# Routing table of a mixture-of-experts layer: token numbers scattered to DRAM in place of products of one-hots

## The chip, the cores and the metric

The kernel runs on 1 core of one Trainium2 chip. The metric is the device time in microseconds (us), from the first to the last instruction of a launch and a little around it. Before the change the median of 3 runs is 1421.68 us (1418.47 to 1430.12).

## The reference

One decoder layer on x of shape (4, 512, 512) in float32, the four batches being independent up to the experts:

```python
x = layernorm(x + causal_self_attention(x))       # 16 heads of 32, with a layernorm before the projections
x = layernorm(x + causal_attention(x, ctx, ctx))  # no projections; masked scores are -10000
x = layernorm(x + moe(x))
# moe: the (4 * 512) tokens, 64 experts, 8 per token, at most 512 // 2 = 256 tokens per expert
logits = xf @ router_weight;  probs = softmax(logits);  topw, topi = top_k(probs, 8)
order = argsort(flat_e);  pos = place of each choice within its expert;  valid = pos < 256
xe[expert, pos] = xf[token]
ye = down(silu(gate(xe)) * up(xe));   out[token] += ye[expert, pos] * weight
```

So each of 2048 tokens has 8 choices, and every choice has a place in one of 64 x 256 = 16384 slots. The experts need for each slot the number of the token in it. That list is the subject here.

## The kernel before, in words

There are three phases with a barrier between them. The **attention phase** does both attentions, the layernorms, the router and the list of slots for all four batches, from the start to about 823 us. The **expert phase** goes through the 64 experts (to about 1381 us): POOL gathers an expert's 256 rows with two indirect DMAs (L1369), PE multiplies, and POOL adds the results into DRAM with two more (L1377). The **final phase** does the last layernorm.

In the attention phase the work is cut into 32 units: a batch, an attention (0 or 1) and a group of four heads. Each unit goes through steps: `k`, `q`, `S` (scores, L839), `max` and `turn` (row maxima), `T` (transposed scores, L869; ACT takes the exponential at L1013; POOL clears the masked corner with affine_select at L725), `pv` (L887), `sum` and `denom` (L896), `out` (ACT L1019), and for attention 1 `tail`, `back`, `divide`. Per batch there are `stat2`, `norm2`, `x2T`, `lg` (router logits), `logits` (top 8), `places` (where in its expert each choice lies) and then the slots. `timeline()` gives every step a position in time plus a value of the table SHIFT, sorts, and every engine walks that one list, `STEPS`, and does its own part of each step. So each engine runs in program order, and semaphores are the only link between engines. Small PSUM results all go through one bank, `misc`, which each next user may fill only when the last one has been read.

The slots before: `places` leaves for each token's 8 choices a slot number, split into `row8` (slot // 128) and `col8` (slot % 128). A batch has 8 `slot` parts of 4 choices. For each part DVE writes a 128 x 512 tile of ones where the row matches (L1258), then four 128 x 128 tiles that hold the token's number plus one where the column matches (L1262); PE multiplies the four pairs into `misc` (L953); and DVE adds the product to `slot_ids` (L1272, `collect`). For batches 0 to 2 the two tiles lie in the two `tmp` buffers that `xT`, `k`, `q` and `x2T` also use, and each part is collected by itself; for the last batch, when the probabilities' buffers are free, all eight parts have room and are summed in PSUM. At the very end L1275 and L1278 put padding numbers into empty slots and write `slots`, the index list of the experts' gathers.

Of the kernel before, what the change touches and what calls it, by code (L numbers as in the profile page):

```python
# [21 lines left out]
F32 = mybir.dt.float32  # L22
F32R = mybir.dt.float32r
BF16 = mybir.dt.bfloat16
I32 = mybir.dt.int32
# [4 lines left out]
P = 128  # L30
# [45 lines left out]
def slot_start(n):  # L76
# [48 lines left out]
    ('load_ctx', 0): -70.4673, ('load_ctx', 0, 'b0'): -3.0623, ('load_ctx', 0, 'bl'): 30.0652, ('load_wo', '*'): 25.5092,  # L125
    ('load_wo', 0): -9.9576, ('load_wo', 0, 'b0'): -23.2911, ('load_wo', 0, 'bl'): -11.5974, ('load_wv', '*'): 88.3788,
    ('load_wv', 0): -74.7685, ('load_wv', 0, 'bl'): -8.9774, ('load_x', '*'): -35.023, ('load_x', 0): 33.9147,
    ('load_x', 0, 'b0'): -447.0775, ('load_x', 0, 'bl'): -4.9196, ('logits', '*'): -2.6681, ('logits', 0): 11.7498,
    ('logits', 0, 'b0'): 1.2653, ('logits', 0, 'bl'): 197.2776, ('max', 0, 0): 19.0212, ('max', 0, 0, 0): -18.2149,
    ('max', 0, 0, 0, 'b0'): -97.2051, ('max', 0, 0, 1): -23.8952, ('max', 0, 0, 1, 'b0'): -73.0723, ('max', 0, 0, 2): -23.2774,  # L130
    ('max', 0, 0, 2, 'b0'): -45.3154, ('max', 0, 0, 3): -24.733, ('max', 0, 0, 3, 'b0'): -37.1448, ('max', 1, 0): 14.0951,
    ('max', 1, 0, 0): -16.7669, ('max', 1, 0, 0, 'bl'): 7.3818, ('max', 1, 0, 1): -16.8616, ('max', 1, 0, 1, 'bl'): 22.8993,
    ('max', 1, 0, 2): -26.7387, ('max', 1, 0, 2, 'bl'): 28.1569, ('max', 1, 0, 3): -23.3298, ('max', 1, 0, 3, 'bl'): 57.7503,
    ('norm', 0, 0): -1.7793, ('norm', 0, 0, 0): 4.4909, ('norm', 0, 0, 0, 'b0'): -23.649, ('norm', 0, 0, 1): 3.0915,
    ('norm', 0, 0, 1, 'b0'): -25.0674, ('norm', 0, 0, 2): 2.5944, ('norm', 0, 0, 2, 'b0'): -17.9555, ('norm', 0, 0, 3): -4.4791,
# [71 lines left out]
def shift(kind, n, i):  # L207
# [7 lines left out]
    elif kind in ("slot", "collect"):  # L215
# [1457 lines left out]
```

## Time and profile before

| | us |
|---|---|
| median of 3 runs | 1421.68 |
| profiled execution, its own time | 1424.08 |
| its span, first to last instruction | 1422.4 |
| mean granted TensorE clock | 0.946 |

The profile is of one execution. Busy times are of instructions alone; a wait is put down to the instruction that released it. Matmuls are pipelined and their ends are modelled, so that a group of matmuls is best measured from its own start to the start of the next. A float32 matmul leaves two records.

### The profile page before, as it was taken

How to read it: one execution, taken by the hardware profiler on the slowest of the kernel's cores; microseconds unless marked ns; L12 is line 12 of the kernel's file. 1: busy time of each engine (PE TensorE's matmuls, PEld its weight loads, DVE VectorE, ACT ScalarE, POOL GpSimd, SP SyncE). 2: the span in 40 equal slices, each digit the busy share in tenths (PEclk: the TensorE clock that was granted, in tenths of full speed). 3: DMA queues.
4: the chain of work that ended last, by engine and by line, in shares of the span. 5: the costliest groups of instructions: out<-in, count | busy, mean ns of one | idle time of the engine just before them, and what ended most of it. 6: DMA issues, size and time to landing. Idle time of an engine off the chain costs nothing. (4 is left out here: it accounts for less than half of the span.)

```text
span 1422.4 us, 27732 instructions
## 1 busy us (share of the span) xinstructions
PE 1212.6 (85%) x10992; PEld 938.4 (66%) x10992; DVE 1022.6 (72%) x1768; ACT 741.4 (52%) x1094; POOL 654.6 (46%) x671
## 2 busy tenths in 40 slices
PE   4998999999988999988876559999999999999930
PEld 3655665666655666555554459888888889888820
DVE  5667657885688865897877557777777777777727
ACT  4353445453444534544351047777777777777720
POOL 4032124532244322244234037777776778766635
PEclk9999999999999999999997579999999999999975
DMA  7414020111031111110100159999999999999968
GB/s 254 168 59 148 1 90 2 61 61 61 12 113 60 61 60 61 35 31 2 60 5 9 55 206 266 280 273 279 286 274 282 285 274 296 269 280 270 269 109 303
DMA packets 91183, 212.24 MB, mean 149 GB/s; under 512 B 13744, under 2 KB 25008, under 8 KB 88752
## 3 DMA queue, kind: packets, MB, share of 16 engines
q1 hardware_dynamic: 62384, 139.16, 29.5%
q0 software_dynamic: 28672, 71.32, 21.2%
q8 instruction: 88, 1.44, 0.4%
q14 instruction: 39, 0.32, 0.1%
HBM read 153.76 MB, written 56.69 MB: 148 GB/s over the span
## 5 line engine op out<-in xcount | busy, mean ns | idle before, releaser
L1377 POOL DMA_INDIRECT residual_sum<-y,slots x128 | 242.6, 1896 | 121.8 <-ACT y L1489 102.3
L725 POOL TENSOR_SCALAR_AFFINE_SELECT p<-p 128x256 f32<-128x256 f32 x256 | 128.1, 518 | 352.8 <-ACT p L1013 349.4
L1403 PE MATMUL ps_gu<-exT_hi,gu_hi 128*128 128x256 f32 x768 | 224.6, 293 | 0.0
L1112 DVE TENSOR_REDUCE neg_max<-pair 128x2 f32<-128x1024 f32 (+3 forms) x256 | 195.1, 816 | 35.3 <-PE pair L847 34.6
L1403 PE MATMUL ps_gu<-exT_hi,gu_lo 128*128 128x256 f32 x768 | 219.3, 286 | 0.0
L1403 PE MATMUL ps_gu<-exT_lo,gu_hi 128*128 128x256 f32 x768 | 219.1, 285 | 0.0
L1013 ACT ACTIVATE p<-pair 128x1024 f32<-128x1024 f32 (+1 forms) x192 | 158.7, 879 | 104.6 <-PE pair L869 103.9
L1517 DVE TENSOR_TENSOR gu_lo<-gu,gu_hi 128x1536 fp32r<-128x1536 f32 x64 | 112.6, 1759 | 121.7 <-ACT gu_hi L1452 121.7
L1369 POOL DMA_INDIRECT xe<-x_and_gates,slots x128 | 142.3, 1112 | 41.0 <-issue 27.9
L1403 PEld LDWEIGHTS ps_gu<-exT_hi,gu_hi 128*128 128x128 f32 x768 | 150.2, 196 | 0.1
L1403 PEld LDWEIGHTS ps_gu<-exT_lo,gu_hi 128*128 128x128 f32 x768 | 149.3, 194 | 0.0
L1403 PEld LDWEIGHTS ps_gu<-exT_hi,gu_lo 128*128 128x128 f32 x768 | 148.9, 194 | 0.0
L1452 ACT ACTIVATE gu_hi<-gu 128x1536 fp32r<-128x1536 f32 x64 | 95.0, 1485 | 64.0 <-DMA gu<-in_gate_up 63.7
L1397 PE MATMUL ps_x<-eident,xe 128*128 128x128 f32 x512 | 78.2, 298 | 40.5 <-DVE exT_lo L1527 24.7
L1397 PEld LDWEIGHTS ps_x<-eident,xe 128*128 128x128 f32 x512 | 69.3, 211 | 58.8 <-issue 34.7
L1431 PE MATMUL ps_y<-dn_hi,h_hi 128*128 128x512 f32 x256 | 101.3, 396 | 2.0 <-DVE h_lo L1545 2.0
L1431 PE MATMUL ps_y<-dn_hi,h_lo 128*128 128x512 f32 x256 | 100.8, 394 | 0.0
L887 PE MATMUL o_bank<-p,vals 128*32 128x512 f32 (+3 forms) x1024 | 88.1, 444 | 1.2 <-POOL p L725 1.2
L1527 DVE TENSOR_TENSOR exT_lo<-ps_x,exT_hi 128x1024 fp32r<-128x1024 f32 x64 | 78.4, 1224 | 7.1 <-ACT exT_hi L1466 5.1
L1489 ACT ACTIVATE y<-ps_y,gate_col 128x512 f32<-128x512 f32 x128 | 79.9, 675 | 4.5 <-PE ps_y L1431 4.5
L1481 ACT ACTIVATE h_hi<-h 128x512 fp32r<-128x512 f32 x64 | 40.5, 632 | 77.9 <-DVE h L1539 77.5
L1466 ACT ACTIVATE exT_hi<-ps_x 128x1024 fp32r<-128x1024 f32 x64 | 64.8, 1012 | 6.6 <-PE ps_x L1397 6.6
(216 smaller groups left out, 2773.7 us busy)
## 6 DMA issues: line engine op xcount, KB each, us to landing
gu<-in_gate_up SPq DMA_DIRECT2D x64, 768.0 KB, 8.0
dn<-in_down SPq DMA_DIRECT2D x64, 256.0 KB, 4.2
dn<-in_down SPq DMA_DIRECT2D x64, 128.0 KB, 5.6
w_hi_vo<-wv_wo_halves SPq DMA_DIRECT2D x7, 1024.0 KB, 4.8
w_lo_vo<-wv_wo_halves SPq DMA_DIRECT2D x7, 1024.0 KB, 7.9
xn<-in_x SPq DMA_DIRECT2D x4, 1024.0 KB, 5.2
x<-in_x SPq DMA_DIRECT2D x4, 1024.0 KB, 10.7
residual_sum<-zeros SPq DMA_DIRECT2D x16, 256.0 KB, 5.3
```

The source lines that it names most:

```text
L725: last = pool.affine_select(out=corner, in_=corner, compare_op=ALU.is_ge, fill=0.0, base=0, pattern=[[0, 2], [1, P]], channel_multiplier=-1)
L887: last = nc.tensor.matmul(o_bank[j * DH:(j + 1) * DH, S - width:S], v[:, kb, head * DH:(head + 1) * DH], probs[i][n % 2][:, j, at:at + wid ...
L1013: act.activation(probs[i][n % 2][:, heads(h), :], pair_of("T", n, i, h)[:, :, 0:width], ACT.Exp, scale=SCALE).then_inc(exped, 1)
L1112: last = dve.tensor_reduce(neg_max[n % 2][:, qi, heads(h)], pair_of("S", n, i, h)[:, :, at:at + width], AX.X, ALU.max, negate=True)
L1369: pool.indirect_dma_start(xe[i][:, t, :], None, xg, bass.IndirectOffsetOnAxis(ap=slots[:, e, t:t + 1], axis=0)).then_inc(gathered[i], 16)
L1377: pool.indirect_dma_start(acc[e % 2], bass.IndirectOffsetOnAxis(ap=slots[:, e, t:t + 1], axis=0), y[e % 2][:, t, :], None, compute_op=ALU. ...
L1397: last = nc.tensor.transpose(ps_x[:, c, t * P:(t + 1) * P], xe[e % 4][:, t, c:D:NC_], ident[:, :])
L1403: last = nc.tensor.matmul(dst, s, m, start=(n == 0), stop=(n == len(ops) - 1))
L1431: last = nc.tensor.matmul(ps_y[:, t, :], s, m, start=(n == 0), stop=(n == len(ops) - 1))
L1452: act.activation(gu_hi[i][:, :, :], gu[i][:, :, :], ACT.Copy).then_inc(gu_hi_done, 1)
L1489: last = act.activation(y[e % 2][:, t, :], ps_y[:, t, :], ACT.Identity, scale=gate_col[e % 4][:, t, :])
L1517: dve.tensor_tensor(gu_lo[i][:, :, :], gu[i][:, :, :], gu_hi[i][:, :, :], ALU.subtract).then_inc(gu_lo_done, 1)
```

## The change

For batches 0 to 2 nothing is multiplied any more. `places` ends with one list of slot numbers per token and choice, `slot8` (a choice beyond its expert's 256 gets 65536 added and is dropped by the bounds check). POOL then issues 32 indirect DMAs a batch, the step `scatter`: each takes one choice of 128 tokens and writes the 128 token numbers, 4 bytes each, to their slots in `token_table`, a zeroed array in DRAM. After the last of the 96 has landed, SP reads the table back into `slot_ids` (step `load_table`), and the last batch's product, which stays as it was, is added to it. `tmp` has four users instead of five. The table SHIFT has been written anew, so that all other steps stand in a somewhat different order too (749 steps are common to both).

```diff
 SHIFT = {
-    ('S', 0, 0): 3.2873, ('S', 0, 0, 0): -6.211, ('S', 0, 0, 0, 'b0'): -107.8262, ('S', 0, 0, 1): -12.9126,
...
-        for n in range(SLOT_PARTS):
-            put(b3 + 54.0 + (2.5 if b + 1 < B else 0.6) * n, "slot", b, n)
-            if b + 1 < B or n == SLOT_PARTS - 1:
-                put(b3 + 54.05 + (2.5 if b + 1 < B else 0.6) * n, "collect", b, n)
+        if b + 1 < B:
+            for n in range(NT * TOPK):
+                put(b3 + 54.0 + 0.8 * n, "scatter", b, n)
+        else:
+            for n in range(SLOT_PARTS):
+                put(b3 + 54.0 + 0.6 * n, "slot", b, n)
+            put(b3 + 59.0, "collect", b, SLOT_PARTS - 1)
+        if b + 2 == B:
+            put(b3 + 80.0, "load_table", b)
...
+        table = nc.dram_tensor("token_table", [SLOTS, 1], F32).ap()
...
+        slot8 = sb("slot8", [P, NT, TOPK], I32)
...
+                elif kind == "load_table":
+                    sp.wait_ge(tokens_stored, (B - 1) * 16 * NT * TOPK)
+                    sp.dma_start(slot_ids[:, :], table.rearrange("(p n) a -> p (n a)", p=P)).then_inc(table_loaded, 16)
...
+                sp.dma_start(table.rearrange("(p n) a -> p (n a)", p=P), zeros[:, :]).then_inc(init_stored, 16)
...
+                elif kind == "scatter":
+                    t, j = i // TOPK, i % TOPK
+                    if i == 0:
+                        pool.wait_ge(init_stored, INIT_STORES)
+                        pool.wait_ge(routed, n + 1)
+                    pool.indirect_dma_start(
+                        table, bass.IndirectOffsetOnAxis(ap=slot8[:, t, j:j + 1], axis=0), ids_all[:, n * NT + t:n * NT + t + 1], None,
+                        bounds_check=SLOTS - 1, oob_is_err=False).then_inc(tokens_stored, 16)
...
+                    if n + 1 < B:
+                        dve.tensor_scalar(row8[:, :, :], key8[:, :, :], 0.0, 65536.0, ALU.is_equal, ALU.mult)
+                        dve.drain()
+                        if n:
+                            dve.wait_ge(tokens_stored, n * (16 * NT * TOPK))
+                        dve.scalar_tensor_tensor(out=slot8[:, :, :], in0=key8[:, :, :], scalar=-1.0, in1=row8[:, :, :],
+                                                 op0=ALU.add, op1=ALU.add).then_inc(routed, 1)
+                        return
...
                 elif kind == "collect":
-                    if n + 1 < B or i == SLOT_PARTS - 1:
-                        wait_misc(dve, ("slot", n, i if n + 1 < B else 0))
...
+                    wait_misc(dve, ("slot", n, 0))
+                    dve.wait_ge(table_loaded, 16)
+                    dve.tensor_tensor(slot_ids[:, :], slot_ids[:, :], misc[:, 0:P], ALU.add).then_inc(slot_read, 1)
```

Three places show how the order moves. The first is PE near the end of the last batch, before the change: `T`, `pv` and `denom` of the last unit, and among them the slot parts of batch 2 (L953).

```order
L869 MATMUL pair<-maxT,pick 128x384 x4
L869 MATMUL pair<-part_q_hi,part_k_hi 128x128 x4
L869 MATMUL pair<-part_q_lo,part_k_hi 128x128 x4
L869 MATMUL pair<-part_q_hi,part_k_lo 128x128 x4
L869 MATMUL pair<-maxT,pick 128x128 x4
L953 MATMUL misc<-tmp 128x128 x4
L869 MATMUL pair<-part_q_hi,part_k_hi 128x256 x4
```

After the change the same place, in the new line numbers (`T` is L890), has no product; the 24 groups of four L953 matmuls on `tmp` are gone from PE, and the last batch's own on `p` stay.

```order
L890 MATMUL pair<-maxT,pick 128x384 x4
L890 MATMUL pair<-part_q_hi,part_k_hi 128x128 x4
L890 MATMUL pair<-part_q_lo,part_k_hi 128x128 x4
L890 MATMUL pair<-part_q_hi,part_k_lo 128x128 x4
L890 MATMUL pair<-maxT,pick 128x128 x4
L908 MATMUL o_bank<-p_0,vals 32x384 x4
```

The second place is POOL while batch 1 is scattered and batch 2 begins, after the change (L738 are the selects, L749 and L751 `tail`, L768 the scatters): up to four scatters stand between two groups of selects, and once eight, which also wait for `routed`. Before the change the selects follow each other there without anything between them but the steps `tail` and `divide`.

```order
L738 AFFINE_SELECT p_0<-p_0 128x2x128 x4
L768 DMA token_table<-ids_all,slot 16384x1 x2
L738 AFFINE_SELECT p<-p 128x2x128 x2
L768 DMA token_table<-ids_all,slot 16384x1 x2
L738 AFFINE_SELECT p_1<-p_1 128x2x128 x2
L768 DMA token_table<-ids_all,slot 16384x1 x4
L749 TENSOR_TENSOR e_cnt<-e_mask,behind 128x16
L751 TENSOR_TENSOR tail<-suffix,e_mask 128x512
L738 AFFINE_SELECT p_1<-p_1 128x2x128 x4
L749 TENSOR_TENSOR e_cnt<-e_mask,behind 128x16
L751 TENSOR_TENSOR tail<-suffix,e_mask 128x512
L768 DMA token_table<-ids_all,slot 16384x1 x8
```

The third is the end of POOL's part of the phase, after the change: the last `divide`, the inverse deviation of the last batch's `stat2`, then the last 24 scatters of batch 2, then the barrier. Before the change the barrier followed the inverse deviation at once.

```order
L758 TENSOR_TENSOR tail<-tail,rden 128x512
L762 TENSOR_TENSOR x_1<-x_1,tail 128x4x128
L704 TENSOR_SCALAR var<-mv 128x4
L706 TENSOR_TENSOR rstd<-var,power 128x4
L768 DMA token_table<-ids_all,slot 16384x1 x24
L345 UNCONDITIONAL_BRANCH
```

## Rows read from the trace of the kernel before

**Rows 1.** Busy time of each engine by stage; window, then engines, granted clock, DMA.
```profile
core 0: us, PE busy (x) PEld busy (x) DVE busy (x) ACT busy (x) POOL busy (x), PEclk, DMA share, GB/s
120.00:398.00 278.00, 260.95 (x2768) 173.39 (x2766) 191.74 (x348) 130.90 (x197) 79.56 (x127) 0.99 0.17 59
398.00:763.00 365.00, 323.45 (x3680) 213.47 (x3680) 290.93 (x569) 161.98 (x247) 128.62 (x195) 0.97 0.12 42
763.00:823.00 60.00, 31.00 (x175) 26.04 (x166) 37.99 (x119) 4.05 (x9) 8.25 (x9) 0.63 0.11 38
823.00:1381.00 558.00, 502.39 (x3456) 461.58 (x3456) 399.32 (x576) 393.30 (x577) 385.35 (x258) 0.96 0.97 264
```

**Rows 2.** Groups of instructions, 398 to 763 us: busy, mean ns | idle before, releasers.
```profile
L725 POOL TENSOR_SCALAR_AFFINE_SELECT p<-p 128x256 f32<-128x256 f32 x134 | 67.3, 519 | 150.8 <-ACT p L1013 149.1
L1262 DVE TENSOR_SCALAR tmp<-counting,col,ids_all 128x128 f32<-128x128 f32 x84 | 36.1, 490 | 0.0
L953 PE MATMUL misc<-tmp 128*128 128x128 f32 x168 | 25.2, 296 | 18.8 <-DVE tmp L1262 14.3 <-DVE denT L1146 4.5
L1258 DVE TENSOR_TENSOR tmp<-counting,row 128x512 f32<-128x512 f32 x22 | 15.4, 700 | 0.2
```

**Rows 3.** Timeline of PE, one slot part and its successor: start, duration, instruction.
```profile
442.56 1.16 PE L953 MATMUL misc<-tmp 128*128 128x128 f32 x8 [1.27 <-DVE denT L1146]
443.65 1.50 PE L887 MATMUL o_bank<-p,vals 128*32 128x384 f32 x24
```

**Rows 4.** Timeline of POOL, the selects that this L887 needs.
```profile
435.06 1.86 POOL L725 TENSOR_SCALAR_AFFINE_SELECT p<-p 128x256 f32<-128x256 f32 x4 [1.49 <-ACT p L1013]
```

**Rows 5.** Timeline of ACT: `out` of batches 0, 1 and 2, attention 1, group 1.
```profile
210.41 0.59 ACT L1019 ACTIVATE outT<-o_bank 128x512 f32<-128x512 f32 x1
...
378.92 0.59 ACT L1019 ACTIVATE outT<-o_bank 128x512 f32<-128x512 f32 x1
...
568.59 0.59 ACT L1019 ACTIVATE outT<-o_bank 128x512 f32<-128x512 f32 x1
```

**Rows 6.** The two long stretches of low clock within the stage, as windows.
```profile
413.40:420.20 6.80, 6.12 (x60) 4.04 (x62) 3.78 (x8) 3.48 (x5) 2.77 (x4) 0.50 0.01 2
642.10:648.90 6.80, 4.88 (x18) 3.87 (x22) 2.23 (x6) 0.00 (x0) 1.43 (x3) 0.50 0.01 2
```

**Rows 7.** Timelines of ACT and PE around the last unit's end.
```profile
763.72 0.60 ACT L1023 ACTIVATE denT<-misc 128x512 f32<-128x512 f32 x1 [0.91 <-PE misc L896]
...
766.97 1.13 PE L953 MATMUL misc<-tmp 128*128 128x128 f32 x8 [3.32 <-DVE tmp L1262]
...
781.44 1.12 PE L781 MATMUL misc<-ident,x 128*128 128x128 f32 x4 [0.45 <-DVE slot_ids L1272]
```

**Rows 8.** Timelines of POOL and DVE: last inverse deviation, and the last collect.
```profile
777.20 1.47 POOL L693 TENSOR_TENSOR rstd<-var,power 128x4 f32<-128x4 f32 x1
...
821.41 0.29 DVE L1272 TENSOR_TENSOR slot_ids<-slot_ids,misc 128x128 f32<-128x128 f32 x1 [1.32 <-PE misc L953]
```

**Rows 9.** POOL's indirect DMAs by line: ns min/median/max; then the gathers' landing.
```profile
L1369 POOL DMA_INDIRECT xe<-x_and_gates,slots x128: 946/1021/2476, 823.9 to 1336.6; - x128
...
L1377 POOL DMA_INDIRECT residual_sum<-y,slots x128: 1557/1622/3147, 854.4 to 1369.6; - x128
...
DMA to landing us min/median/max: 4.7/6.1/8.2
```

**Rows 10.** Timelines of POOL and DVE: gathers and DVE beside each other.
```profile
826.70 0.95 POOL L1369 DMA_INDIRECT xe<-x_and_gates,slots  x1 [0.30 <-issue]
...
829.21 2.04 POOL L1369 DMA_INDIRECT xe<-x_and_gates,slots  x1 [0.30 <-issue]
...
828.67 1.76 DVE L1517 TENSOR_TENSOR gu_lo<-gu,gu_hi 128x1536 fp32r<-128x1536 f32 x1 [6.22 <-ACT gu_hi L1452]
```

**Rows 11.** DMA issues: count, KB each, median us to landing.
```profile
residual_sum<-zeros SPq DMA_DIRECT2D x16, 64.0 KB, 2.5
...
gcol<-in_L_attn_ln_g SPq DMA_DIRECT2D x1, 2.0 KB, 5.2
```

More of the change, by code:

```diff
@@ new lines @@
+    ('back', 1, 0, 0): -6.903, ('back', 1, 0, 0, 'bl'): 58.4383, ('back', 1, 0, 1): -5.679, ('back', 1, 0, 1, 'bl'): 89.8757,
+    ('back', 1, 0, 2): -18.8986, ('back', 1, 0, 2, 'bl'): 109.1237, ('back', 1, 0, 3): -18.7928, ('back', 1, 0, 3, 'bl'): 127.6784,
+    ('blocks', '*'): -87.9319, ('blocks', 0): 72.5749, ('blocks', 0, 'b0'): -19.7595, ('blocks', 0, 'bl'): 2.648,
+    ('denom', 0, 0): -6.0534, ('denom', 0, 0, 0): 8.6321, ('denom', 0, 0, 0, 'b0'): -58.6914, ('denom', 0, 0, 1): 6.7549,
+    ('denom', 0, 0, 1, 'b0'): -26.9151, ('denom', 0, 0, 2): 1.0248, ('denom', 0, 0, 2, 'b0'): -19.7096, ('denom', 0, 0, 3): -4.1235,
@@ new lines @@
+    ('out', 1, 0, 2): 5.9788, ('out', 1, 0, 2, 'bl'): 94.1378, ('out', 1, 0, 3): 6.2432, ('out', 1, 0, 3, 'bl'): 104.0551,
+    ('places', '*'): 40.2368, ('places', 0): -17.0683, ('places', 0, 'b0'): -10.2432, ('places', 0, 'bl'): 267.4391,
+    ('projA', '*'): -8.7427, ('projA', 0): 1.3381, ('projA', 0, 'b0'): -4.5636, ('projA', 0, 'bl'): -1.7267, ('projA', 1): 6.4406,
+    ('projA', 1, 'b0'): -2.2391, ('projA', 1, 'bl'): -2.5265, ('projB', '*'): -9.6221, ('projB', 0): 3.5335,
+    ('projB', 0, 'b0'): -2.3858, ('projB', 0, 'bl'): -3.1807, ('projB', 1): 7.208, ('projB', 1, 'b0'): 1.7382,
[18 rows of a table added]
@@ new lines @@
+    ('residual', '*'): 226.5621, ('residual', 0): -222.906, ('residual', 0, 'b0'): -223.9624, ('residual', 0, 'bl'): -2.491,
+    ('scatter', 0): 50.73, ('scatter', 0, 0): -17.0722, ('scatter', 0, 1): -14.5414, ('scatter', 0, 2): -3.0538,
+    ('scatter', 0, 3): -1.0241, ('scatter', 0, 4): 1.7681, ('scatter', 0, 5): 13.887, ('scatter', 0, 6): 27.4808,
+    ('scatter', 0, 7): 32.6143, ('scatter', 1): 30.6315, ('scatter', 1, 0): -5.9563, ('scatter', 1, 1): -5.9691,
+    ('scatter', 1, 2): -4.188, ('scatter', 1, 3): -0.9814, ('scatter', 1, 4): 9.4215, ('scatter', 1, 5): 29.8256,
@@ new lines @@
+    ('scatter', 1, 6): 35.3812, ('scatter', 1, 7): 56.8231, ('scatter', 2): 211.9319, ('scatter', 2, 0): -179.29,
+    ('scatter', 2, 1): -174.4584, ('scatter', 2, 2): -27.8296, ('scatter', 2, 3): 37.8865, ('scatter', 2, 4): 64.4623,
+    ('scatter', 2, 5): 77.2026, ('scatter', 2, 6): 83.1787, ('scatter', 2, 7): 97.7836, ('slot', 3): 517.5193,
+    ('slot', 3, 0): -150.5926, ('slot', 3, 1): -114.3342, ('slot', 3, 2): -95.3764, ('slot', 3, 3): -85.9834, ('slot', 3, 4): 33.6167,
+    ('slot', 3, 5): 143.5963, ('slot', 3, 6): 182.1594, ('slot', 3, 7): 321.5881, ('stat2', '*'): 44.4853, ('stat2', 0): -50.1691,
@@ new lines @@
+    ('stat2', 0, 'b0'): 0.5508, ('stat2', 0, 'bl'): 129.5224, ('store_w', 0): -8.4501, ('suffix', '*'): 2.7154,
+    ('suffix', 0): -9.0246, ('suffix', 0, 'b0'): -5.0819, ('suffix', 0, 'bl'): 15.065, ('suffix', 1): -5.7279,
+    ('suffix', 1, 'b0'): -10.2415, ('suffix', 1, 'bl'): 13.6794, ('suffix', 2): 7.4083, ('suffix', 2, 'b0'): -22.0502,
+    ('suffix', 2, 'bl'): 1.7445, ('suffix', 3): 9.7987, ('suffix', 3, 'b0'): 6.4124, ('suffix', 3, 'bl'): 15.0181,
+    ('sum', 0, 0): 9.2226, ('sum', 0, 0, 0): -8.6747, ('sum', 0, 0, 0, 'b0'): -72.7952, ('sum', 0, 0, 1): -6.5251,
@@ new lines @@
+    ('sum', 0, 0, 1, 'b0'): -26.3621, ('sum', 0, 0, 2): -10.4493, ('sum', 0, 0, 2, 'b0'): -24.9297, ('sum', 0, 0, 3): -18.2964,
+    ('sum', 0, 0, 3, 'b0'): -13.0189, ('sum', 1, 0): 21.1242, ('sum', 1, 0, 0): -21.963, ('sum', 1, 0, 0, 'bl'): 38.1088,
+    ('sum', 1, 0, 1): -15.7372, ('sum', 1, 0, 1, 'bl'): 51.9917, ('sum', 1, 0, 2): -28.8022, ('sum', 1, 0, 2, 'bl'): 73.536,
+    ('sum', 1, 0, 3): -30.0328, ('sum', 1, 0, 3, 'bl'): 118.9435, ('tail', 1, 0): 54.8459, ('tail', 1, 0, 0): -36.3562,
+    ('tail', 1, 0, 0, 'bl'): 30.6626, ('tail', 1, 0, 1): -40.3342, ('tail', 1, 0, 1, 'bl'): 28.5785, ('tail', 1, 0, 2): -64.5975,
@@ L214, in shift @@
         keys = [(kind, i)]
+    elif kind == "scatter":
+        keys = [("scatter", n), ("scatter", n, i // 4)]
     elif kind in ("slot", "collect"):
@@ L307 @@
 MISC = {s: n for n, s in enumerate(s for s in STEPS if s[0] in
-        ("turn", "denom", "k", "q", "xT", "v", "x2T", "lg", "places", "suffix", "slot") and (s[0] != "slot" or s[1] + 1 < B or s[2] == 0))}
+        ("turn", "denom", "k", "q", "xT", "v", "x2T", "lg", "places", "suffix", "slot") and (s[0] != "slot" or s[2] == 0))}
 MISC_ORDER = list(MISC)
-TMP = {use: n for n, use in enumerate(use for s in STEPS if s[0] in ("xT", "k", "q", "x2T") or (s[0] == "slot" and s[1] + 1 < B)
-                                      for use in ([s + (0,), s + (1,)] if s[0] == "slot" else [s]))}
+TMP = {s: n for n, s in enumerate(s for s in STEPS if s[0] in ("xT", "k", "q", "x2T"))}
 TMP_ORDER = list(TMP)
@@ L486, in attention_phase @@
         gates_ready = sem("gates_ready")
+        routed = sem("routed")
+        tokens_stored = sem("tokens_stored")
+        table_loaded = sem("table_loaded")
         matched = sem("matched")
@@ L548, in pair_of, with one_hots @@
             return pair[PAIR[kind, n, i, h] % PAIRS]
-        def one_hots(b, i):
-            if b + 1 < B:
-                rows, cols = (tmp[TMP["slot", b, i, which] % 2][:, :] for which in range(2))
-            else:
-                home = (p0[0], p0[1], p13[0], p13[1])[i // 2][:, :, :].rearrange("p j n -> p (j n)")
-                at = i % 2 * 2 * S
-                rows, cols = home[:, at:at + S], home[:, at + S:at + 2 * S]
-            return [half.rearrange("p (k n) -> p k n", n=P) for half in (rows, cols)]
+        def one_hots(i):
+            home = (p0[0], p0[1], p13[0], p13[1])[i // 2][:, :, :].rearrange("p j n -> p (j n)")
+            at = i % 2 * 2 * S
+            return [home[:, lo:lo + S].rearrange("p (k n) -> p k n", n=P) for lo in (at, at + S)]
         def heads(h):
@@ L947, in do @@
                 elif kind == "slot":
-                    last_batch = n + 1 == B
-                    bank = misc if last_batch and i else take_misc(step)
-                    pe.wait_ge(matched, n * SLOT_PARTS + i + 1)
-                    rows, cols = one_hots(n, i)
+                    bank = misc if i else take_misc(step)
+                    pe.wait_ge(matched, i + 1)
+                    rows, cols = one_hots(i)
                     for k in range(CHOICES):
-                        last = nc.tensor.matmul(bank[:, 0:P], rows[:, k, :], cols[:, k, :], start=(k == 0 and not (last_batch and i)),
-                                                stop=(k == CHOICES - 1 and (not last_batch or i == SLOT_PARTS - 1)))
-                    if not last_batch or i == SLOT_PARTS - 1:
+                        last = nc.tensor.matmul(bank[:, 0:P], rows[:, k, :], cols[:, k, :], start=(i == 0 and k == 0),
+                                                stop=(i == SLOT_PARTS - 1 and k == CHOICES - 1))
+                    if i == SLOT_PARTS - 1:
                         last.then_inc(misc_filled, 1)
@@ L1252, in do @@
                 elif kind == "slot":
-                    if n + 1 < B:
-                        for which in range(2):
-                            wait_tmp(dve, step + (which,))
-                    rows, cols = one_hots(n, i)
+                    rows, cols = one_hots(i)
                     t, first = i * CHOICES // TOPK, i * CHOICES % TOPK
```

110 lines of the change are left out of this document (37 added, 73 removed), and 132 rows, old and new, of the table SHIFT.

## The prediction, written before the changed kernel ran

> **What bounds the kernel now.** I read the stages first: in each window the engine that is busy for nearly all of it bounds it. From 398 to 763 us, where the slot parts of batches 0 to 2 stand, PE is busy for 323.45 of 365.00 us (89%), DVE for 290.93 (80%), POOL for 128.62 (35%) [rows 1]. From 120 to 398 us, before any slot, PE is busy for 260.95 of 278.00 (94%). So PE's program sets the pace and the slots make holes in it. From 763 to 823 us no engine is full (PE 31.00 of 60.00): a chain. The expert phase (PE 502.39 of 558.00) starts when `slots` is written and only shifts.
>
> The groups come next [rows 2]: they say what each removed instruction costs and what PE waits for ahead of it. L953 has 168 records here, eight to a part, so 21 of the 24 parts; ahead of them PE idles 18.8 us, 14.3 of it for L1262. A second measure is one period of the units: `out` of the same unit of batches 0, 1 and 2 lies at 210.41, 378.92 and 568.59 [rows 5], so 168.5 us without a slot and 189.7 with eight parts: 21.2 us more for much the same other work.
>
> **The change part by part**, against the profiled run's own time, 1424.08 us; its span is 1422.4, the median of the three runs 1421.68, that is 2.4 lower.
>
> 1. *Products.* From one part's start to its successor's is 443.65 - 442.56 = 1.09 us [rows 3]. 21 x 1.09 = 22.9 us come off PE, which is full there: -22.9.
> 2. *PE's idle time ahead of them*, 18.8 us [rows 2]. All of it goes if the next work is ready, none if another operand is late instead. The 94% of the earlier stage is nearer to all: I take four fifths, -15.
> 3. *Clock.* The 6.8 us from 413.40 and from 642.10 ran at a granted 0.50 (1.2 GHz) with PE busy 6.12 and 4.88 us [rows 6]; both follow waits for a slot part. At 2.4 GHz that work takes half: at most -5.5, at least 0 if the clock falls elsewhere. I take -4.
> 4. *The end of the last unit.* ACT has the denominators at 763.72 + 0.60 = 764.32, but PE stands before a slot part until 766.97 and then runs it for about 1 us, and only then come the transposes of `back`: 3.6 us late. The first x2T transposes wait 0.45 us for the slot sum [rows 7]. -4.
>
> Together -45.9. The period gives an upper bound for 1 to 3: 21 / 8 x 21.2 = 55.7 in place of 41.9 (other users of `misc` and `tmp` wait too).
>
> 5. *DVE* loses 84 small tiles and 22 large ones, 36.1 + 15.4 = 51.5 us of 290.93 [rows 2]. It bounds nothing here; what its lateness cost PE is in 2. Its two new operations on 128 x 32 replace four such: nothing.
> 6. *Scatters amid the units*, 72 of the 96. The price on POOL is not in this trace. The nearest rows are the gather, 1.02 us, and the accumulating scatter, 1.62 us [rows 9], each with 0.30 us before the next [rows 10]: 1.32 to 1.92. I take 1.32, since like the gather it only copies. 72 x 1.32 = 95 us on POOL beside 128.62, over some 320 us: 70%, so POOL does not bound. But it is in order, and a group of four (5.3 us) now stands ahead of selects that PE needs. The selects of one unit end at 435.06 + 1.86 = 436.92 and PE uses them at 443.65 [rows 3, 4]: 6.7 us of cover, so most groups fit. Where they don't I allow 4 us in all; the ends are 0 and, at 1.92 (7.7 us a group, 138 us in all, 83% of POOL), 25 us: 18 groups with 1 to 1.5 us each.
> 7. *The new wait on DVE.* `places` of batches 1 and 2 waits until all earlier scatters have landed. For batch 1 they are long past; for batch 2 the last four stand just ahead on POOL, and behind the waiting DVE are the maxima of units 30 and 31, for which PE and ACT wait. Then eight scatters (10.6 us) stand ahead of the next selects. A landing of 512 four-byte pieces took 5.2 us [rows 11]. I allow +3, ends 0 and 8.
> 8. *The table at the end.* 24 scatters start when POOL is done with the last inverse deviation, 777.20 + 1.47 = 778.67, and `collect` needs the table at 821.41 [rows 8]: 42.7 us, 42 without the wait of 4. 24 x 1.32 = 31.7; landing 5.2; the read back 64 KB, 2.5 [rows 11], and about 0.5 of issue: 39.9. Hidden, with 2 us to spare: 0. At 1.92 it is 46.1 + 8.2 = 54.3: +12. SP has nothing behind its wait but the barrier.
> 9. Table zeroing: one more 64 KB store among 26 at the start, behind nobody's need: 0.
>
> Sum: -45.9 + 4 + 3 = -38.9, so 1385 against 1424.08, and 1383 against the median. I call a difference under 1% (14 us) the same.
>
> The Trainium skill (DMA: Bandwidth & Descriptors, Anatomy of one DMA) gives a DMA from POOL's queue a fixed 2.0 us. If that were paid in series, term 8 would be 24 x 2.0 + 8.2 = 56, and 14 us would show. The trace doesn't agree: gathers follow each other by 1.25 us while each lands after 6.1 [rows 9, 10], so here it is latency.
>
> **The rivals.**
> - *A, the forecast*: 1372 to 1396. Chance 0.52.
> - *B, all of it comes*: 55.7 + 4 and POOL costs nothing: 1422 - 60 = 1362, from 1355 to 1372. For it: POOL's 150.8 us of idle time before selects [rows 2]. Against: the period compares windows whose other work is only much the same. 0.16.
> - *C, the waits pass on*: only terms 1 and 4 come, since PE then waits for maxima or exponentials instead: -26.9 + 7: 1402, from 1396 to 1407. For it: DVE stays at about 75%, and the whole order is written anew. Against: 94% in the earlier stage. 0.14.
> - *D, POOL is crowded*: a scatter takes about 1.9 us, by its own length or because DVE holds it up. A gather took 2.04 us instead of 0.95 while a DVE operation from 828.67 to 830.43 ran beside it [rows 10]; if every second scatter met one, the mean would be 1.32 + 0.5. Then -45.9 + 25 + 8 + 12 = -1: about 1420, from 1405 to 1428. The Trainium skill (SBUF — State Buffer, Who interferes with whom) says that a DVE operation with two SBUF inputs contends with a POOL instruction that reads SBUF; by that rule every two-input `sum` and split on DVE does so, and the trace agrees for this gather. 0.11.
> - *E, slower*: the scatter costs over 2 us, since it writes 4-byte pieces with a bounds check, of which this trace has none on POOL. At 2.5 us (a gather's longest, 2.476 [rows 9]) POOL has 128.62 + 180 = 309 us of work in 320 us and bounds the stage; I put +45 for it, +8 for term 7 and 24 x 2.5 + 8.2 - 42 = +26 for the table: -45.9 + 79 = +33, so 1455. It decides from about 2.0 us. 0.07.
>
> That the change doesn't do what it says I exclude: the products are gone from PE's order.
>
> **How the numbers follow.** The likeliest is A: 1383. Leaving out all of E, most of D and the lower part of B leaves about 0.8 between 1358 and 1410. Faster by over 1% (below 1407.5) are A, B, C and a quarter of D: 0.85. Within 1%: the rest of D, 0.08. Slower: E, 0.07.
>
> **What would show it.** In the new profile: PE's busy share from the first scatter to the last unit at 93% or more and no L953 on `tmp` (1, 2); granted clock without a long half-speed stretch there (3); a period between `out` of the same unit of batches 1 and 2 of about 172 us (1 to 3); `back` of the last unit right behind ACT's copy (4); the scatter's mean at 1.2 to 1.4 us and PE's waits for selects at a few us (6); the wait of `slot8` for scatters at a few us (7); `collect` released by PE's product, not by the table (8). I am wrong if the scatter's mean is over 1.7 us, if `collect` waits for the DMA, or if PE's idle time before `S`, `T` or `pv` has grown by more than 15 us.

## The result, and the profile after

The changed kernel takes 1407.44 us (median of 5 runs, 1404.63 to 1409.68) against 1421.76: a ratio of 0.989, 95% interval 0.9864 to 0.9916. That is 14.3 us gained where 38.9 were forecast. 1407.4 lies inside the range, at its slow end, but the likeliest case had it at 1383. The profiled execution took 1407.23 us, its span is 1405.5.

The stages of [rows 1], from the windows of the kernel after; the last row is the stretch from the first scatter to the last unit's `out`:

```profile
core 0: us, PE busy (x) PEld busy (x) DVE busy (x) ACT busy (x) POOL busy (x), PEclk, DMA share, GB/s
398.00:763.00 365.00, 309.77 (x3601) 201.60 (x3598) 257.13 (x469) 165.42 (x254) 211.43 (x276) 0.96 0.13 44
...
449.50:746.00 296.50, 263.39 (x2996) 172.72 (x2994) 211.12 (x395) 137.76 (x213) 184.51 (x239) 0.98 0.13 45
```

PE is busy for 263.39 of 296.50 us, 89%, as before the change: the products are gone, and the holes are still there. The mean granted clock is no better either: from `stat2` of batch 0 to the last unit it is 0.98 in both kernels (the 0.96 of the first line includes 17 us behind the last unit). The groups of 398 to 763 us, idle time last, tell where PE stands now, beside [rows 2]:

```profile
L768 POOL DMA_INDIRECT token_table<-ids_all,slot x75 | 81.6, 1089 | 23.1 <-issue 19.4 <-DVE slot L1268 3.7
L738 POOL TENSOR_SCALAR_AFFINE_SELECT p<-p 128x256 f32<-128x256 f32 x135 | 62.6, 486 | 93.7 <-ACT p L1033 92.2
L908 PE MATMUL o_bank<-p,vals 128*32 128x256 f32 (+3 forms) x548 | 45.7, 439 | 3.7 <-POOL p L738 3.2 <-ACT outT L1039 0.5
L890 PE MATMUL pair<-part_q_hi,part_k_hi 32*128 32x128 f32 (+3 forms) x268 | 27.2, 389 | 6.8 <-DVE neg_max L1132 5.1 <-ACT p L1033 1.5
L860 PE MATMUL pair<-part_k_hi,part_q_hi 32*128 32x512 f32 (+3 forms) x240 | 24.1, 385 | 14.2 <-DVE neg_max L1132 8.4 <-DVE part_q_lo L1120 2.9 <-ACT p L1033 1.4
L797 PE MATMUL misc<-xT_hi,w_hi_k 128*128 128x512 f32 x20 | 10.4, 519 | 7.9 <-DVE denT L1166 7.9
```

The scatter is 1.09 us here (1.066 over all 96), with 0.30 before the next: the price that I took. But PE now idles 14.2 us ahead of `S`, 7.9 ahead of `k`, 6.8 ahead of `T` and 3.7 ahead of `pv`. Before the change it was 9.7, 0, 2.3 and 1.2 in the same window (`pv`, `T`, `S`):

```profile
L887 PE MATMUL o_bank<-p,vals 128*32 128x256 f32 (+3 forms) x544 | 47.2, 446 | 1.2 <-POOL p L725 1.2
L869 PE MATMUL pair<-part_q_hi,part_k_hi 32*128 32x256 f32 (+3 forms) x260 | 26.5, 393 | 2.3 <-DVE neg_max L1112 1.3 <-ACT p L1013 1.1
L839 PE MATMUL pair<-part_k_hi,part_q_hi 32*128 32x512 f32 (+3 forms) x240 | 23.9, 381 | 9.7 <-DVE neg_max L1112 5.8 <-ACT p L1013 2.7 <-DVE tail L1186 1.2
```

That is 19.4 us more: the 18.8 us ahead of the parts came back elsewhere. `out` of the same unit of batches 1 and 2, on ACT, against [rows 5]:

```profile
368.57 0.60 ACT L1039 ACTIVATE outT<-o_bank 128x512 f32<-128x512 f32 x1 [2.74 <-PE pair L802]
...
554.25 0.60 ACT L1039 ACTIVATE outT<-o_bank 128x512 f32<-128x512 f32 x1 [2.61 <-PE pair L802]
```

The period is 185.7 us; 189.7 before, 172 forecast. The end of the phase went as forecast. POOL's last scatters, SP's read back and DVE's `collect`, against [rows 8]:

```profile
757.93 1.04 POOL L706 TENSOR_TENSOR rstd<-var,power 128x4 f32<-128x4 f32 x1
...
789.28 0.97 POOL L768 DMA_INDIRECT token_table<-ids_all,slot  x1 [0.31 <-issue]
...
791.41 0.33 SPq L611 DMA_DIRECT2D slot_ids<-token_table  x1
...
801.41 0.29 DVE L1293 TENSOR_TENSOR slot_ids<-slot_ids,misc 128x128 f32<-128x128 f32 x1 [1.25 <-PE misc L973]
```

The read back goes out 10 us before `collect`, which PE's product releases and not the table. From the last inverse deviation to `collect` it is 42.4 us, 42.7 before. Of the 22 us that are missing between these two executions, 19 were lost before 757.93; the other 3 lie in the expert phase, which takes 603.1 us from the write of `slots` to the end of the span, 600.0 before. Two holes stand out. PE, DVE and POOL at the first:

```profile
401.53 0.28 PE L890 MATMUL pair<-maxT,pick 32*128 32x128 f32 x4
406.10 0.80 PE L797 MATMUL misc<-xT_hi,w_hi_k 128*128 128x512 f32 x1 [4.29 <-DVE denT L1166]
```

```profile
398.66 3.93 DVE L1256 TENSOR_TENSOR chosen_sum<-chosen_sum,chosen_bf 128x64 bf16<-128x64 bf16 x4
402.66 1.38 DVE L1258 TENSOR_TENSOR logit<-logit,chosen 128x256 f32<-128x256 f32 x1
...
398.79 4.97 POOL L716 TENSOR_TENSOR x<-x,bo_rows 128x512 f32<-128x512 f32 x4
```

POOL's step `residual` of batch 2 (the four additions of L716) runs beside DVE's router chain of batch 0, and four small additions take 3.93 us. In the kernel before they took 0.99, and `residual` came 12 us after them (DVE, then POOL):

```profile
392.00 0.99 DVE L1236 TENSOR_TENSOR chosen_sum<-chosen_sum,chosen_bf 128x64 bf16<-128x64 bf16 x4
...
404.50 5.95 POOL L703 TENSOR_TENSOR x<-x,bo_rows 128x512 f32<-128x512 f32 x4 [4.05 <-DMA x<-in_x]
```

Behind that chain on DVE stands `denT`, which PE needs. One period later it happens again with `residual` of batch 3 (3.59 us ahead of 586.98), and around the end of each of the two waits the granted clock falls to its lower level (1.2 GHz; 0.54 over 6.9 us), PE being busy for 5.5 of these:

```profile
404.70:411.60 6.90, 5.50 (x16) 3.92 (x16) 3.23 (x9) 0.00 (x0) 0.68 (x2) 0.54 0.01 4
585.60:592.50 6.90, 5.53 (x16) 3.91 (x16) 3.49 (x8) 0.00 (x0) 6.05 (x10) 0.54 0.77 265
```

The first hole holds no scatter: the new order put `residual` there, and my sum had priced the new order at nothing. In the second the scatters have a part too (e3).

### The profile page after: what moved, and what is told of

Read it like the earlier page. It is cut to its first block and busy times, and to the rows that moved or that the text cites. A ratio compares the mean times of both kernels' runs of the same rounds, so it can differ in the third digit from the quotient of the medians.

```text
span 1405.5 us, 27314 instructions
## 1 busy us (share of the span) xinstructions
PE 1182.8 (84%) x10800; PEld 914.7 (65%) x10800; DVE 969.7 (69%) x1618; ACT 740.4 (53%) x1094; POOL 756.3 (54%) x767
## 5 line engine op out<-in xcount | busy, mean ns | idle before, releaser
L738 POOL TENSOR_SCALAR_AFFINE_SELECT p<-p 128x256 f32<-128x256 f32 x256 | 124.6, 507 | 314.1 <-ACT p L1033 310.7
L768 POOL DMA_INDIRECT token_table<-ids_all,slot x96 | 102.3, 1066 | 29.5 <-issue 25.8
```

What stands on the lines that cost most here:

```text
L738: last = pool.affine_select(out=corner, in_=corner, compare_op=ALU.is_ge, fill=0.0, base=0, pattern=[[0, 2], [1, P]], channel_multiplier=-1)
L768: pool.indirect_dma_start(table, bass.IndirectOffsetOnAxis(ap=slot8[:, t, j:j + 1], axis=0), ids_all[:, n * NT + t:n * NT + t + 1], None, ...
```

## The experiments

The change is two changes: scatters in place of products, and a new order of everything else. Theory 1: the new order has a price of its own. Theory 2: PE's waits pass on whatever the order (rival C). Theory 3: the scatters cost it on POOL. "Old order" is that of the kernel before, "new order" that of the kernel after.

**e1: old order, scatters.**

```diff
 SHIFT = {
-    ('S', 0, 0): 0.2833, ('S', 0, 0, 0): 0.1813, ('S', 0, 0, 0, 'b0'): -221.8539, ('S', 0, 0, 1): -6.8134,
+    ('S', 0, 0): 3.2873, ('S', 0, 0, 0): -6.211, ('S', 0, 0, 0, 'b0'): -107.8262, ('S', 0, 0, 1): -12.9126,
...
-                put(b3 + 54.0 + 0.8 * n, "scatter", b, n)
+                put(SCATTER_AT[b][n], "scatter", b, n)
```

> The program after the change, but its common steps in the order of the kernel before (its old SHIFT); each scatter stands as many common steps behind places as it does after the change. Theory 1, the rewritten order costs time of its own (batch 0 reached stat2 6 us later, with nothing removed there yet): this kernel is 6 to 10 us faster than the one after the change, 1397 to 1402, and stat2 of batch 0 is back at about 323 us. Theory 2, PE's waits pass on to other operands whatever the order (my rival C): within 4 us of the kernel after the change, 1403 to 1411. Theory 3, the scatters cost the gain on POOL: also about 1407, or more, since this order was not made for them.

Measured: 1395.09 us (1392.03 to 1399.99), ratio to the kernel before 0.9813 (0.9782 to 0.9843). 12 us faster than the change as it was made, with the same scatters, and 2 us below theory 1's range. `stat2` of batch 0 ended at 326.7 us, not at 323.

**e2: new order, products.** The common steps' values of the changed table in the kernel before, with slot parts put in by hand.

```diff
-            put(b3 + 54.0 + (2.5 if b + 1 < B else 0.6) * n, "slot", b, n)
+            put(SLOT_AT[b][n] if b + 1 < B else b3 + 54.0 + 0.6 * n, "slot", b, n)
```

> The program before the change with all its products, its common steps in the order of the changed kernel; slot parts stand about as many common steps behind places as before. Theory 1: slower than the kernel before, 1428 to 1436, 6 us of it before any slot part. Theories 2 and 3: the order is worth little by itself, 1418 to 1428. A placing of slot parts that nobody tuned may add to it, so the stretch up to stat2 of batch 0 (323.6 us before the change, 329.8 after) is the cleaner reading: 330 by theory 1, 324 by the others.

Measured: 1527.23 us. My placing spoils it, as its PE group shows, with 86.0 us of waiting for tiles that DVE wrote too late:

```profile
L974 PE MATMUL misc<-tmp 128*128 128x128 f32 x192 | 42.5, 391 | 86.0 <-DVE tmp L1283 84.3 <-ACT maxT L1023 1.7
```

Only its beginning can be read: `stat2` of batch 0 ended at 334.0 us, on theory 1's side. e6 shows that even this mark misleads.

**e3 and e4: neither products nor scatters**, in the new and in the old order.

```diff
-                elif kind == "scatter":
-                    t, j = i // TOPK, i % TOPK
...
+                elif kind == "scatter" and n == 0 and i == 0:
+                    pool.wait_ge(init_stored, INIT_STORES)
...
-                        if n:
-                            dve.wait_ge(tokens_stored, n * (16 * NT * TOPK))
```

> The kernel after the change without its 96 scatters and without the two waits for them; the table stays empty, so the lists hold the last batch's tokens alone. Theory 3, POOL's scatters hold up selects: 1392 to 1398, 10 to 15 us faster than the kernel after the change. Theories 1 and 2: scatters cost at most 4 us, 1403 to 1408. The attention phase, which ended at 801.7 us after the change, is the reading that the shorter lists can't touch: 788 to 792, or 798 to 802.

> As the run without scatters, in the order of the kernel before: what taking away the products of batches 0 to 2 gives by itself. My forecast's terms 1 to 4: 1421.7 - 46 = 1376. Theory 1: 1388 to 1396 (the products, some of the idle time). Theory 2: the products' own 23 us and 3 more, 1394 to 1400. Theory 3: about 1380, with a gap of over 10 us to the same order with scatters.

Measured: 1398.05 (e3, ratio 0.9824, 0.9792 to 0.9857) and 1378.79 us (e4, 0.9698, 0.9667 to 0.9729). Both leave most tokens out of the experts' lists, so the last write of `slots` is read beside the times: 791.6 us in e3 against 802.2 in the change, and 777.4 in e4. By the figures put down before, theory 3 comes true: scatters cost 9.4 us in the new order and 16.3 in the old one. So does theory 1, though its figure for e4 was missed: without a scatter in either, the two orders differ by 19.3 us.

In the old order, taking the products away gives 45.6 us against that series' 1424.37, where my terms 1 to 4 are 45.9. That close a match is luck (without experts it is 40.4, below). PE from the end of `stat2` of batch 0 to the last unit's denominators, before the change and in e4:

```profile
323.60:763.70 440.10, 397.01 (x4442) 262.73 (x4436) 336.42 (x669) 195.63 (x299) 144.67 (x225) 0.98 0.13 45
326.60:724.00 397.40, 365.56 (x4276) 238.15 (x4268) 285.75 (x535) 195.14 (x300) 147.79 (x226) 1.00 0.14 50
```

That is 31.4 us less work (26.9 by terms 1 and 3) and 11.3 us less idle time (15 by term 2). Theory 2 is true in part: ahead of `S` and `T` PE now idles 12.4 and 6.7 us. But most of the idle time ahead of the parts does go.

Of the two waits for `denT`, e3 keeps the first without any scatter, and nearly loses the second:

```profile
406.70 0.79 PE L791 MATMUL misc<-xT_hi,w_hi_k 128*128 128x512 f32 x1 [4.29 <-DVE denT L1160]
580.48 0.50 PE L791 MATMUL misc<-xT_hi,w_hi_k 128*128 128x512 f32 x1 [0.46 <-DVE denT L1160]
```

At the second place the order and the scatters act together: in the change three scatters stand on POOL shortly ahead of `residual`, which starts at 579.91 us beside DVE's router chain; in e3 it starts at 569.95 and is over before most of that chain.

The windows of e4 and of e1, from near `stat2` of batch 1 to that of batch 2 and from there to that of batch 3, show what the scatters take back:

```profile
500.00:660.00 160.00, 147.96 (x1685) 95.74 (x1683) 116.20 (x209) 75.85 (x118) 57.02 (x88) 1.00 0.12 42
660.00:736.00 76.00, 54.48 (x761) 35.03 (x760) 47.35 (x108) 33.78 (x53) 32.98 (x51) 0.95 0.09 31
```

```profile
500.00:670.00 170.00, 151.07 (x1681) 96.86 (x1679) 118.80 (x209) 74.85 (x117) 96.77 (x127) 0.97 0.12 40
670.00:752.00 82.00, 59.03 (x762) 36.21 (x760) 45.65 (x106) 33.78 (x53) 46.02 (x64) 0.90 0.08 29
```

The same work takes 10 and 6 us longer, 3 and 4.5 of them because PE itself is busy longer at a lower clock. POOL and PE of e1 show a place:

```profile
655.73 0.97 POOL L779 DMA_INDIRECT token_table<-ids_all,slot  x1 [0.30 <-issue]
656.71 1.30 POOL L735 TENSOR_TENSOR suffix<-vals 128x512 f32<-128x512 f32 x1
658.08 1.26 POOL L737 TENSOR_TENSOR suffix<-vals,suffix 128x512 f32<-128x512 f32 x1
...
659.49 2.05 PE L952 MATMUL misc<-suffix,ones 128*128 128x512 f32 x2 [4.27 <-POOL suffix L737]
```

Four scatters (from 651.79) stand ahead of POOL's step `blocks`, whose result PE needs. I had priced POOL's selects, and not this step.

**e5: `residual` of batches 2 and 3 moved**, in the kernel after the change.

```diff
-        put(-39.0 if b == 0 else a0 + 26.0, "residual", b)
+        put(-39.0 if b == 0 else a0 + 26.0 + (0.0, 0.0, 3.9055, 16.4400)[b], "residual", b)
```

> The kernel after the change with one kind of step moved: POOL's residual additions of batches 2 and 3 (x<-x,bo_rows, 5 us each) stand behind places and the selects that follow it, instead of right behind logits of the batch before, where they ran beside DVE's router chain and each operation of it took two to four times as long. Theory 1, the new order's price sits in these two places (PE waits of 4.3 and 3.6 us for denT and 6.8 us at half clock after each): 1407.4 - 7.9 - 6.8 = 1393, between 1391 and 1399. Theory 2, the idle time goes elsewhere: 1404 to 1410.

Measured: 1399.75 us (1395.99 to 1405.44), ratio 0.9828 (0.9797 to 0.9859): 7.7 us, between the figures of the two theories. Both waits are gone. But in the profiled execution the last write of `slots` came at 801.8 us, against 802.2 in the change. There PE waits 10.0 us ahead of `T` (6.8 in the change), and the clock falls where it had not fallen in the change:

```profile
480.50:487.30 6.80, 5.93 (x24) 2.83 (x24) 4.99 (x5) 1.41 (x2) 5.78 (x6) 0.50 0.01 0
```

Median and profile disagreed, so I repeated it without experts (e11).

**e6: the old order up to `stat2` of batch 0**, then the new one.

```diff
+TABLE = OLD_SHIFT
+EARLY = timeline()
+EARLY = EARLY[:EARLY.index(("stat2", 0, 0)) + 1]
+TABLE = SHIFT
-STEPS = timeline()
+STEPS = EARLY + [step for step in timeline() if step not in EARLY]
```

> The kernel after the change, but its first 298 common steps, to stat2 of batch 0, in the order of the kernel before; the rest in the new order. Theory 1: of the new order's price 3 to 4 us arise before stat2 of batch 0 (330.0 against 326.6 us), so 1402 to 1405, with that stat2 back at about 327. Theory 2: what batch 0 wins early is waited away later, 1406 to 1409.

Measured: 1406.65 us (1403.03 to 1416.06), ratio 0.9884 (0.9848 to 0.992). `stat2` is back at 325.1 us, and nothing is gained at the end: theory 2's figure here. The new order does other work before that mark, so the mark alone is no price. My reading of it was wrong.

**e7: four scatters moved behind `blocks`**, in the old order.

```diff
+HELD = [("scatter", 1, n) for n in (20, 21, 22, 23)]
+STEPS = [step for step in STEPS if step not in HELD]
+AT = STEPS.index(("blocks", 3, 0)) + 1
+STEPS[AT:AT] = HELD
```

> The old order with scatters, four scatters of batch 1 moved from ahead of POOL's step blocks of batch 3 to behind it. They held that step for 5.1 us, PE then waited 4.3 us for suffix, and the clock fell for 6.8 us. Theory 1, a scatter costs time just where PE waits for the POOL step behind it, and the fall of the clock comes with the wait: 1395 - 4.3 - 3.4 = 1387 to 1391. Theory 2, it is POOL's total load of 123 us that counts, wherever it stands: 1393 to 1397.

Measured: 1393.55 us (1390.06 to 1395.82), ratio 0.9776 (0.9746 to 0.9805): 1.5 us less than e1, which is within the spread, where 4 to 8 were expected: theory 2's figure. The wait for `suffix` is gone. But the eight scatters of batch 2 still stand ahead of selects, and there PE waits longer than in e1 (2.25 us), so the run does not decide between the theories:

```profile
724.17 1.93 PE L923 MATMUL o_bank<-p,vals 128*32 128x384 f32 x16 [3.58 <-POOL p L753]
```

**e8: every scatter in POOL's idle time.** The old order; groups of 1 to 7 scatters behind those POOL steps after which POOL waited 2 us or more in e4, and 29 behind the last inverse deviation.

```diff
 SCATTER_AT = (
-    (241.922927, 244.759827, 245.006240, 245.929153, 249.288733,
...
+    (221.139675, 221.141050, 222.933000, 223.139200, 233.345114,
...
-    (319.622112, 319.812775, 319.813950, 320.217872, 323.423128,
...
+    (318.854243, 318.981686, 319.109129, 319.236571, 319.364014,
...
-    (432.127742, 432.136983, 432.694702, 432.716403, 432.738105,
...
+    (466.506633, 509.454300, 510.121100, 516.258913, 516.271926,
...
```

> The old order with all 96 scatters, each placed where POOL was idle in the run of the old order without scatters: groups of 1 to 7 behind steps after which POOL waited 2 us or more; batch 2 has 3 amid the units and 29 behind the last inverse deviation. Theory 1 (a scatter in POOL's idle time is free): 1378.8 to 1384, and the table, with 29 x 1.28 + 4 = 41 us of the 43, still does not hold collect. Theory 2 (POOL's load counts, or it slows DVE beside it): 1390 to 1396.

Measured: 1389.8 us (1384.14 to 1394.32), ratio 0.9758 (0.9724 to 0.9791). The profile has `slots` written at 783.1 us, 11 before e1 and 6 behind e4 (777.4). The medians gave 5.3 us, about half of that, at the edge of theory 2's figure. One reason was my own, on SP: the read back stood ahead of the last batch's stores of x, which waited behind it for 29 scatters and went out at 780.87 (at 738.31 in e17):

```profile
780.49 0.33 SPq L622 DMA_DIRECT2D slot_ids<-token_table  x1
780.87 0.43 SPq L641 DMA_DIRECT2D x_and_gates<-x  x1
```

**e9 to e16: without experts.** The executions of one kernel differ by 5 to 13 us (18 in e2). From the write of `slots` to the end of the span the profiled ones of the two kernels and of e1 and e3 to e6 take between 595.1 us (e1) and 605.0 (e3), so I left the expert phase out.

```diff
-        expert_phase(nc, gate_up, down, xg, acc, slots)
```

> The kernel after the change without its expert phase (the final phase adds up the residual alone), so that the attention phase can be timed without the experts' scatter of some 10 us between executions. Alone it tells how far the executions of the attention phase agree: if within 3 us, differences of 3 us between these runs mean something. Level: 802 us to the last write of slots, and about 45 for the rest, so 840 to 855.

> The old order with scatters, without its expert phase. Theory 1, the new order costs time in the attention phase by itself: 8 to 12 us less than the kernel after the change without experts. Theory 2, the 12 us between the two whole kernels come mostly from the experts: 0 to 4 us less.

> The new order with POOL's residual additions of batches 2 and 3 moved away from the router chain, without experts. Theory 1 (these two places hold much of the new order's price): 4 to 9 us less than the kernel after the change without experts. Theory 2 (the whole kernel's gain of 7.7 us was scatter of the experts, since its profiled attention phase ended no earlier): 0 to 2 us less.

> The old order with each scatter in POOL's idle time, without experts. Theory 1 (a scatter in idle time is free, one ahead of a step that PE waits for is not): 8 to 12 us less than the old order with scatters, as the profiles have it (783.1 against 794.3 us at the last write of slots). Theory 2 (POOL's load counts): 0 to 5 us less, as the medians of the whole kernels have it.

> The kernel before without its expert phase: the level from which the attention phase's gains are counted. By the profiles 20 us above the kernel after the change without experts: 869. If the sum of my terms 1 to 4 is right, 46 us above the old order with neither products nor scatters.

> The old order with neither products nor scatters, without experts. By the profiles 17 us below the old order with scatters: 820. Theory 1 (only scatters ahead of something that PE waits for cost time): 4 to 8 us below the kernel with scatters in POOL's idle time, 822 to 826; if POOL's load itself costs, more than 10 below, under 820.

> The new order with neither products nor scatters, without experts: 12 to 16 us above the same in the old order (the price of the new order by itself), and 8 to 12 us below the kernel after the change without experts (the price of the scatters in it).

> The kernel after the change, without experts, with both edits: the old order up to stat2 of batch 0, and the residual additions of batches 2 and 3 moved. If these places make up the new order's price: 835 to 839, as the old order with scatters (836.5). If the old beginning gives nothing, as in the whole kernel: 841 to 844, as with the residual additions alone.

| without experts, median us (4 runs each, lowest to highest) | products | scatters | neither |
|---|---|---|---|
| old order | 863.8 (862.8 to 866.2) | 836.5 (834.4 to 837.7) | 823.5 (822.2 to 825.0) |
| new order | - | 849.2 (842.1 to 850.8) | 839.0 (836.9 to 843.0) |

Beside the table: `residual` moved (e11) 842.7 (841.4 to 845.4), with the old beginning too (e16) 842.6 (835.9 to 847.7), scatters placed (e12) 829.8 (828.6 to 833.1). In the old order the executions now agree within 5 us, in the new one they still differ by 4 to 12, so part of the spread belongs to that order, and the 3 us that e9 asked for were missed. Theory 1 holds: the new order costs 12.7 us with scatters and 15.5 without, and the ranges do not overlap. `residual` is 6.5 of that by the medians, though the ranges of e9 and e11 overlap: DVE's four additions take 1.00 us again in e11, and `residual` follows 9 us later:

```profile
402.02 1.00 DVE L1255 TENSOR_TENSOR chosen_sum<-chosen_sum,chosen_bf 128x64 bf16<-128x64 bf16 x4
...
411.20 5.40 POOL L715 TENSOR_TENSOR x<-x,bo_rows 128x512 f32<-128x512 f32 x4
```

e16 adds nothing to it, and its executions spread over 12 us. Where the other 6 to 9 us of the new order lie stays open. The profiles of e3 and e4 have it in three stages: by the ends of `stat2`, e3 is 3.7 us longer up to batch 0, 4.9 from there to batch 1 (where the first collision lies), 0.9 to batch 2 and 4.8 to batch 3.

The scatters cost 10.2 us in the new order, 13.1 in the old one, 6.3 where POOL was idle. The gain from e10 to e12, 6.8 us, lies between the figures of the two theories, and the profiles say why: `slots` is written at 778.94 us in e12 and at 778.28 in e14, with no scatter at all. Amid the units the placed scatters cost next to nothing there; the rest of the 6.3 lies between that write and the next phase, 5.9 us in e12 and 0.6 in e14.

**e17 and e18: as e8 and e12, with the read back as SP's last step.**

```diff
-            put(516.624274, "load_table", b)
+            put(2000.0, "load_table", b)
```

> The old order with the scatters in POOL's idle time, and the read back of the table as the last step of SP, behind the stores of the last batch. If the 5 us between the last write of slots and the first load of the experts came from those stores standing behind the wait for scatters: 1382 to 1387. If from the experts' own scatter: 1387 to 1393 as before.

> The same without experts: 823 to 826 (829.8 less 5), 0 to 2 us above the old order with neither products nor scatters (823.5). If the stores had not been the reason: 828 to 831.

Measured: 1387.25 us (1383.41 to 1389.39), ratio 0.975 (0.9721 to 0.9779), and 826.8 without experts (824.2 to 828.0). Of the 5 us expected, 2.5 and 3.0 came. The stores are on time. What is late now is most likely POOL. The next phase (L1390) begins 8.17 us after its last scatter, while `slots` is written at 779.54 + 0.29:

```profile
774.42 1.32 POOL L779 DMA_INDIRECT token_table<-ids_all,slot  x1 [0.31 <-issue]
783.91 0.20 POOL L1390 MEMSET eident<- 128x128 f32 x1 [8.17 <-POOLq L356]
```

e18 has 8.16 us at the same place. That POOL holds the barrier is inferred: DVE had ended at 779.83, SP stood waiting for 6.3 us, and in the change, where POOL's last scatter ends 12 us before the write of `slots`, the next phase begins 0.3 us after that write. By this, 29 scatters at the end are about three too many; a version with 26 wasn't tried. e17 is the fastest of the kernels that scatter all 96: 20 us below the change as it was made, 33 below the kernel before.

## Why the prediction was wrong, point by point

| part, us | forecast | measured without experts | whole kernel |
|---|---|---|---|
| terms 1 to 4: products, idle time, clock, end | -45.9 | -40.4 | -45.6 |
| terms 6 to 8: scatters | +7 | +10.2 | +9.4 |
| the other steps' new order | 0 | +15.5 | +19.3 |
| sum | -38.9 | -14.7 (directly: 849.2 - 863.8 = -14.6) | -16.9 |

The last column mixes two series of runs, in which the kernel before took 1421.76 and 1424.37. Without experts the sum is off by 24.2 us: 15.5 for the new order, 5.5 for terms 1 to 4, 3.2 for the scatters.

- **The step that failed** is one that isn't in the sum. The text of the change said that the 749 common steps stand in a somewhat different order, and I gave that 0 us without a row or a bound. It cost 12.7 us with the scatters and 15.5 without. "The whole order is written anew" came up once, in rival C. The rows for it were at hand in the order itself: `residual` moved from behind `places` to between `logits` and `places`. I also had the row that shows POOL and DVE holding each other up [rows 10], and used it for the scatters alone.
- **Terms 1 to 3** had the right mechanism for the change by itself, and were a little large: with term 4, 40.4 us of 45.9 came. In e4 the products' time is gone, with 11.3 us of idle time where I had 15, and the granted clock of the stretch is 1.00. In the changed kernel term 2 was taken by the waits ahead of `S`, `k`, `T` and `pv`, and term 3 by the half-clock stretches around the two waits for `denT`. My sign for 1 and 2, a PE share of 93%, was missed (89%), and so was the period of 172 us.
- **Term 4** was right: from ACT's copy to the end of the last inverse deviation it is 9.1 us, 14.4 before, a gain of 5.2 for 4. The copy and `back` of the last unit follow each other:

```profile
749.26 0.60 ACT L1043 ACTIVATE denT<-misc 128x512 f32<-128x512 f32 x1 [2.57 <-PE misc L917]
...
749.95 0.63 PE L802 MATMUL pair<-ident,outT 128*128 128x128 f32 x4 [0.75 <-issue]
```

- **Term 6**: the unit price was right (1.066 + 0.30 us against 1.32). Its cost was mis-sized: I counted the cover of the selects alone, and no fall of the clock behind a wait. In the old order `suffix` shows both (the clock is 0.65 from 655 to 662 us). In e7 one such wait, taken away alone, gave no gain clear of the spread; e12 takes them away together, which halves the price.
- **Term 7**: the wait of `slot8` on DVE was nothing: DVE idled 0.2 us ahead of its three instructions. What it was to bring with it, eight scatters ahead of selects, came: POOL waits up to 2.3 us for the list, and in e1 and e7 PE waits 2.3 and 3.6 us for the selects behind.
- **Term 8** was right at 24 scatters (0), and wrong in one clause: with more scatters there the limit is not the table but, as inferred from e17, POOL's own end of the phase.
- **The rivals.** C's time (1402) was nearest, at a chance of 0.14; 1407.4 lies at the end of its range (1407) and within D's (from 1405). Its reason is true in part: in the changed kernel the waits passed on, mostly because of where steps were put; in the old order 11.3 us of idle time went. B, D and E fall: the scatter is neither free nor 1.9 us.
- The signs that I had named for being wrong did not show, apart from the missed ones above: scatter mean under 1.7 us, `collect` not waiting for the DMA, and 11.5 us more idle time ahead of `S`, `T` and `pv` where 15 was my limit. They all looked at the scatters.

## What to carry to other kernels

A change that comes with a new order is two changes: price the order by looking, on each engine, at which steps now run at the same time and which result PE waits for behind them, or give its price a range. Work put on an idle engine costs little by its load, and much where it stands ahead of the one small step that the busiest engine waits for; place it by the idle time in the trace, and mind what is queued behind its waits on every queue, SP's too. Where executions differ by more than the effect, leave out a phase that makes them differ, and see whether the rest then agrees.

## What the runs showed of the hardware

- Four small DVE additions (128x64 bf16) took 3.93 us beside POOL's additions of 128x512 f32, and 0.99 us away from them; POOL's four took no longer than elsewhere (4.97 us). The Trainium skill (SBUF — State Buffer, Who interferes with whom) says that a DVE operation with two SBUF inputs contends with a POOL operation that reads SBUF; the trace agrees. Here the short operations paid; at another place of e3 POOL's four took 6.51 us.
- With the waits of 4.29 and 3.59 us came 6.9 us at a granted 0.54, with PE busy for 5.5. By these rows 5.5 us of work at 0.54 are 3.0 at full clock, so I estimate the fall at some 2.5 us a wait. e5 did not give that back: it took both waits away, and its clock fell elsewhere.
- The next phase began 8.17 and 8.16 us after POOL's last indirect DMA (e17, e18), though SP, which waits for all scatters to land, had gone on 1.15 us after that instruction's end (776.89 against 775.74, in e17).
